# Loading x only in transposed layout, and making its centred rows with the first products on TensorE

## The edit

x is no longer loaded in natural layout. Each first product takes two weights side by side, `W_u` or `W_i` and a centred unit matrix, so that a pass writes 128 columns: the dense product and x with its row mean taken off. The weights are loaded once for 128 partitions, doubled by the host, and six of them are centred on VectorE before the first product. ScalarE copies the rows of x out of PSUM, VectorE scales and adds. The products go in ten groups of one chunk each; from the seventh on they reuse banks. `xT` is loaded in three parts of 256, 512 and 512 KB. The second sweep's result is no longer centred by row sums, but copied.

```diff
-W_USER, W_ITEM, W_L1_0, W_L1_1, W_L1_2, W_SELF, W_NEIGH, W_UNIT = range(8)
+W_USER, W_CENTRE, W_ITEM, W_L1_2, W_SELF, W_NEIGH, W_L1_0, W_L1_1, W_UNIT = range(9)
+N_CENTRED = 6
-E_ORDER = [1, 5, 6, 2, 3, 7, 8, 4, 9]
+E_ORDER = [0, 5, 1, 6, 2, 7, 3, 8, 4, 9]
+XT_PARTS = [slice(0, C), slice(C, 3 * C), slice(3 * C, 5 * C)]
...
+        dense_banks = [b[:].rearrange("p (t w d) -> p t w d", w=2, d=D) for b in
+                       acc_next + [nat_banks[0], nat_banks[1]] + tr + acc_next + [nat_banks[0], nat_banks[1]]]
... SyncE
-            sp.dma_start(w_sb[0:D], weights).then_inc(weights_loaded, 16)
-            sp.dma_start(w_sb[D:P], weights).then_inc(weights_loaded, 16)
-            for h in range(2):
-                sp.dma_start(xT_sb[:, h * HALF * D:(h + 1) * HALF * D], xT[:, h * HALF * D:(h + 1) * HALF * D]).then_inc(xT_loaded[h], 16)
-            for part, rows in x_parts:
-                sp.dma_start(part, x[:, rows, :]).then_inc(x_loaded, 16)
+            sp.dma_start(w_sb[:], weights).then_inc(weights_loaded, 16)
+            for part, cols in zip(xT_loaded, XT_PARTS):
+                sp.dma_start(xT_sb[:, cols], xT[:, cols]).then_inc(part, 16)
...
-                elif b["slot"] in X_SLOTS:
-
-                    sp.wait_ge(x_copied, 2)
... ScalarE
+            for g, c in enumerate(E_ORDER):
+                act.wait_ge(dense_done, g + 1)
+                x_at = 0 if c * TC >= USERS // P else 1
+                nc.scalar.copy(feat[X_BUF][:, c * TC:(c + 1) * TC, :], dense_banks[g][:, :, x_at, :]).then_inc(x_copied, 1)
... TensorE
+            pe.wait_ge(weights_centred, 1)
+            for g in range(NC // 2):
+
+                if g in (0, 1, 3):
+                    pe.wait_ge(xT_loaded[(g + 1) // 2], 16)
+                if g >= 3:
+
+                    pe.wait_ge(e_ready, 2 * (g - 3) + 2)
+                for q in range(TC):
+                    for h in range(2):
+                        part = slice(h * D, h * D + D)
+                        first = W_USER if (h * NC // 2 + g) * TC < USERS // P else W_CENTRE
+                        last = nc.tensor.matmul(dense_banks[2 * g + h][:, q, :, :], xT_sb[part, (g * TC + q) * P:(g * TC + q + 1) * P],
+                                                w_sb[part, first:first + 2, :].rearrange("p w d -> p (w d)"), start=True, stop=True)
+                        if q == TC - 1:
+                            last.then_inc(dense_done, 1)
...
+                if k == first_turn:
+
+                    pe.wait_ge(e_ready, 6)
... VectorE, results of the second sweep
-                    centre(src)
+
+                    link(V.tensor_copy(h1[:], src))
+                    spread()
... VectorE, start
+            dve.wait_ge(weights_loaded, 16)
+            centred = w_sb[:, 0:N_CENTRED, :]
+            link(V.tensor_reduce(w_sum[:], centred, AX.X, ALU.add))
+            V.scalar_tensor_tensor(centred, w_sum[:].unsqueeze(2).to_broadcast([P, N_CENTRED, D]), -1.0 / D,
+                                   centred, ALU.mult, ALU.add).then_inc(weights_centred, 1)
...
+            for g, c in enumerate(E_ORDER):
+                rows = slice(c * TC, (c + 1) * TC)
+                x_at = 0 if c * TC >= UT else 1
+
+                dve.wait_ge(x_copied, g + 1)
+                link(V.tensor_tensor(h0[:], dense_banks[g][:, :, 1 - x_at, :], bcast4(dg_sb[:, rows]), ALU.mult))
+                V.tensor_tensor(feat[OPERAND[0]][:, rows, :], h0[:], feat[X_BUF][:, rows, :], ALU.add).then_inc(e_ready, 1)
+                dve.wait_ge(e_ready, g + 1)
```

More of the change, by code:

```diff
@@ L14 @@
 SLOTS = 18
-X_SLOTS = (16, 17)
 BLOCK = TC * C
@@ L66, with e_known_for @@
 HALF = NT // 2
-E_GROUPS = [range(0, 8), range(HALF, HALF + 8), range(8, 16), range(HALF + 8, HALF + 16), range(16, HALF), range(HALF + 16, NT)]
-E_ORDER = [1, 5, 6, 2, 3, 7, 8, 4, 9]
-def e_groups_of(j):
-    return max(g for g, tiles in enumerate(E_GROUPS) for t in range(j * TC, (j + 1) * TC) if t in tiles) + 1
+E_ORDER = [0, 5, 1, 6, 2, 7, 3, 8, 4, 9]
+XT_PARTS = [slice(0, C), slice(C, 3 * C), slice(3 * C, 5 * C)]
+def e_known_for(j):
+    return E_ORDER.index(j) + 1
 HELD_COLUMNS = 2
@@ L121, in plan @@
         rows = [r for r in EARLY if i in EARLY[r]]
-        natural = [j for j in (E_ORDER if i == 0 else range(NC)) if j not in rows]
+        natural = [j for j in ([5, 1, 6, 2, 7, 3, 8, 4, 9] if i == 0 else range(NC)) if j not in rows]
         starts = {1 + 4 * q: r for q, r in enumerate(rows)}
@@ L192, in plan @@
     for k, b in enumerate(bufs):
-        slot = min(range(SLOTS), key=lambda q: (-1 if q in X_SLOTS else -2) if held[q] is None else bufs[held[q]]["last"])
+        slot = min(range(SLOTS), key=lambda q: -1 if held[q] is None else bufs[held[q]]["last"])
         b["slot"], b["before"] = slot, held[slot]
@@ L199, in plan, with layers_kernel @@
     return steps, bufs, turns, ends
-def layers_kernel(nc, out, Anat, At, x, xT, weights, vecs, diag, par, eye):
+def layers_kernel(nc, out, Anat, At, xT, weights, vecs, diag, par, eye):
     f32 = mybir.dt.float32
@@ L272, in layers_kernel @@
     rowsum_of_buf = {steps[k]["buf"]: q for k, q in rowsum_number.items()}
+    first_turn = min(k for k, st in enumerate(steps) if st["part"] == TURN)
     turned_use = {st["turn"]: k for k, st in enumerate(steps) if st["source"] == "turned"}
@@ L298, in layers_kernel @@
         acc_sb = [sb(f"acc_sb{q}", [P, C]) for q in range(2)]
-        w_sb = sb("weights_sb", [P, 8, D])
+        w_sb = sb("weights_sb", [P, 9, D])
+        w_sum = sb("weight_sums", [P, N_CENTRED])
         v_sb = sb("vectors_sb", [P, 5, D])
@@ L322, in layers_kernel @@
         acc_next = [ps(f"acc_next{q}", [P, C]) for q in range(2)]
-        nat = [ps(f"nat{q}", [P, 2, TC, D]) for q in range(2)]
+        nat_banks = [ps(f"nat{q}", [P, C]) for q in range(2)]
+        nat = [b[:].rearrange("p (a t d) -> p a t d", a=2, d=D) for b in nat_banks]
         tr = [ps(f"transposed{q}", [P, C]) for q in range(2)]
@@ L328, in layers_kernel @@
         inputs_loaded = sem("inputs_loaded")
-        x_loaded = sem("x_loaded")
-        xT_loaded = [sem(f"xT_loaded{h}") for h in range(2)]
+        xT_loaded = [sem(f"xT_loaded{h}") for h in range(3)]
+        weights_centred = sem("weights_centred")
         weights_loaded = sem("weights_loaded")
@@ L352, in layers_kernel @@
         out_stored = sem("out_stored")
-        N_INPUTS = 4
+        scales_loaded = sem("scales_loaded")
+        N_INPUTS = 2
         def bcast4(ap):
@@ L402, in _ @@
         def _(act):
-            act.dma_start(dg_sb[:], diag).then_inc(inputs_loaded, 16)
-            act.dma_start(par_sb[:], par).then_inc(inputs_loaded, 16)
+            act.dma_start(dg_sb[:], diag).then_inc(scales_loaded, 16)
+            act.dma_start(par_sb[:], par).then_inc(scales_loaded, 16)
             act.dma_start(eye_sb[:], eye).then_inc(inputs_loaded, 16)
             act.dma_start(v_sb[:], vecs).then_inc(inputs_loaded, 16)
+            for g, c in enumerate(E_ORDER):
+                act.wait_ge(dense_done, g + 1)
+                x_at = 0 if c * TC >= USERS // P else 1
+                nc.scalar.copy(feat[X_BUF][:, c * TC:(c + 1) * TC, :], dense_banks[g][:, :, x_at, :]).then_inc(x_copied, 1)
             for t in range(len(turns)):
@@ L485, in _ @@
                     pe.wait_ge(x_ready, known)
-                if s == 0 and part == THIS and e_groups_of(st["J"]) > e_known:
-                    e_known = e_groups_of(st["J"])
+                if s == 0 and part == THIS and e_known_for(st["J"]) > e_known:
+                    e_known = e_known_for(st["J"])
                     pe.wait_ge(e_ready, e_known)
+                if k == first_turn:
+                    pe.wait_ge(e_ready, 6)
                 if st["source"] == "turned":
@@ L698, in finish @@
                 dve.wait_ge(x_ready, n + 1)
-            dve.wait_ge(inputs_loaded, 16 * N_INPUTS)
+            dve.wait_ge(weights_loaded, 16)
[3 more added lines that the diff above has]
+                                   centred, ALU.mult, ALU.add).then_inc(weights_centred, 1)
+            dve.wait_ge(weights_centred, 1)
+            dve.wait_ge(scales_loaded, 32)
             link(V.tensor_tensor(pp_sb[:], par_sb[:, 0:4:2], par_sb[:, 1:4:2], ALU.mult))
@@ L705, in _ @@
             link(V.tensor_scalar(dg_sb[:, UT:NT], dg_sb[:, UT:NT], pp_sb[:, 1:2], None, ALU.mult))
[L706 to L728, removed]
+            for g, c in enumerate(E_ORDER):
[5 more added lines that the diff above has]
+                dve.wait_ge(e_ready, g + 1)
+            dve.wait_ge(inputs_loaded, 16 * N_INPUTS)
             link(V.tensor_reduce(s4[:, 0:1], v_sb[:, V_B2, :], AX.X, ALU.add))
@@ L776 @@
     L3 = a["L3_gnn_W"]
-    weights = np.ascontiguousarray(np.stack([
-        a["L0_gnn_W_u"], a["L0_gnn_W_i"], a["L1_gnn_W0"].T, a["L1_gnn_W1"].T, a["L1_gnn_W2"].T,
-        L3[:, :D].T, L3[:, D:].T, np.eye(D, dtype=np.float32)], axis=1))
+    unit = np.eye(D, dtype=np.float32)
```

(4 more changed lines are left out.)

## What the kernel has to compute

```python
x = layernorm(x + L0(x))
# L0: nu = 2048 user rows, the rest are item rows
u = par_u[0] * par_u[1] * (diag_u[:, None] * ego_u @ W_u) + ego_u
i = par_i[0] * par_i[1] * (diag_i[:, None] * ego_i @ W_i) + ego_i
e = concatenate([u, i])
h = adj @ (adj.T @ e)
L0 = (h - mean(h)) * rsqrt(var(h) + 1e-5) * gamma + beta + x
# later layers: three products with w = adj * adj and a weight each;
# A @ x and a row sum; (adj @ x) / (rowsum(adj) + 1) and a weight
```

## Where the time went without the edit

| what | value |
|---|---|
| time of the profiled execution | 1333.62 us |
| span of its profile | 1331.7 us |
| TensorE (PE) busy | 1312.5 us, 99% |
| VectorE (DVE) busy | 451.8 us, 34% |
| ScalarE (ACT) busy | 449.6 us, 34% |
| read from memory | 481.29 MB |
| DMA rate, second to thirteenth of 40 slices | 420 to 422 GB/s |
| longest chain of waits, by engine | PE 91%, DMA 6%, issue 1%, SyncE's queue 1% |
| PEclk, granted TensorE clock | 9 in all 40 slices (0.999 of full speed on the mean) |

### Profiler output for the unedited kernel

One profiled execution on the slowest core, in us unless ns is written; L12 is line 12 of the kernel. 1 busy time (PEld: TensorE's weight loads), 2 busy tenths in 40 slices (PEclk: granted clock), 3 DMA queues, 4 the chain that ended last, 5 costly groups with the idle time before them and its releaser, 6 DMA issues.

```text
span 1331.7 us, 15342 instructions
## 1 busy us (share of the span) xinstructions
PE 1312.5 (99%) x6512; PEld 516.9 (39%) x6512; DVE 451.8 (34%) x669; ACT 449.6 (34%) x373; POOL 50.7 (4%) x55
## 2 busy tenths in 40 slices
PE   7999999999999999999999999999999999999997
PEld 4343444433333333444334444333333444433332
DVE  6777667754222232110011010132111533211323
ACT  1121211212344489655566564045573000000000
POOL 0000000011000000000000000000000000000001
PEclk9999999999999999999999999999999999999999
DMA  9999999999999999998799995899749999979996
GB/s 380 421 421 421 421 421 422 421 420 421 421 421 422 420 406 422 334 324 312 256 377 351 318 325 191 310 422 360 257 160 389 421 392 314 321 252 368 421 420 252
DMA packets 72323, 483.60 MB, mean 363 GB/s; under 512 B 12992, under 2 KB 13248, under 8 KB 13760
## 3 DMA queue, kind: packets, MB, share of 16 engines
q1 hardware_dynamic: 66400, 481.06, 91.9%
q10 hardware_dynamic: 5856, 1.56, 0.5%
HBM read 481.29 MB, written 1.31 MB: 362 GB/s over the span
## 4 chain that ended last, share of the span: by engine, by line
PE 91%; DMA 6%; issue 1%; SPq 1%; DVE 0%; POOLq 0%; POOL 0%; DVEq 0%
PE acc L532 42%; PE acc_next L521 26%; PE acc_next L532 18%; DMA slot<-in_A_natural 4%; DMA slot<-in_A_transposed 2%; PE nat L547 2%; PE transposed L506 2%; SPq L399 1%; PE transposed L570 0%; PE transposed L559 0%; POOLq L284 0%; SPq L386 0%; POOL row_rstd L455 0%; SPq L384 0%; SPq L382 0%
## 5 line engine op out<-in xcount | busy, mean ns | idle before, releaser
L532 PE MATMUL acc<-slot,features 128*64 128x512 f32 x2720 | 625.2, 596 | 5.1 <-DMA slot<-in_A_natural 5.1
L432 ACT ACTIVATE slot<-slot 128x2048 f32<-128x2048 f32 x210 | 394.4, 1905 | 353.7 <-PE acc L532 139.9
L521 PE MATMUL acc_next<-slot,features 128*128 128x512 f32 x792 | 346.2, 595 | 0.0
L532 PEld LDWEIGHTS acc<-slot,features 128*64 128x64 f32 x2720 | 186.2, 137 | 356.4 <-issue 346.5
L532 PE MATMUL acc_next<-slot,features 128*64 128x512 f32 x1144 | 266.2, 593 | 0.0
L521 PEld LDWEIGHTS acc_next<-slot,features 128*128 128x128 f32 x792 | 148.5, 190 | 186.2 <-issue 181.6
L627 DVE TENSOR_TENSOR acc_sb<-acc,partial 128x512 f32<-128x512 f32 x47 | 32.5, 691 | 457.3 <-issue 201.2
L653 DVE TENSOR_REDUCE rowsums_then_x3T<-slot 128x4 f32<-128x2048 f32 x81 | 180.4, 2280 | 7.1 <-DMA slot<-in_A_natural 6.4
L532 PEld LDWEIGHTS acc_next<-slot,features 128*64 128x64 f32 x1144 | 80.6, 137 | 157.8 <-issue 155.0
L420 ACT ACTIVATE partial<-transposed 128x512 f32<-128x512 f32 x76 | 44.7, 594 | 210.1 <-PE transposed L506 210.1
L455 POOL TENSOR_TENSOR row_rstd<-row_square_sum,minus_half 128x4 f32<-128x4 f32 x50 | 50.4, 1008 | 1277.6 <-DVE row_square_sum L599 1277.6
(11 more groups left out here) (58 smaller groups left out, 214.1 us busy)
## 6 DMA issues: line engine op xcount, KB each, us to landing
slot<-in_A_transposed SPq DMA_DIRECT2D x375, 1024.0 KB, 10.3
slot<-in_A_natural SPq DMA_DIRECT2D x81, 1024.0 KB, 27.2
partial<-in_xT SPq DMA_DIRECT2D x2, 640.0 KB, 5.5
out<-features ACTq DMA_DIRECT2D x10, 128.0 KB, 17.5
slot<-in_x SPq DMA_DIRECT2D x1, 1024.0 KB, 8.0
weights_sb<-in_weights SPq DMA_DIRECT2D x2, 128.0 KB, 2.9
slot<-in_x SPq DMA_DIRECT2D x1, 256.0 KB, 8.2
vectors_sb<-in_vecs ACTq DMA_DIRECT2D x1, 160.0 KB, 5.0
```

Of the source, the lines that this page charges most:

```text
L432: nc.scalar.activation(slot_sb[bufs[dst]["slot"]][:], source[:], ACT.Square).then_inc(squares_done, 1)
L521: last = nc.tensor.matmul(bank[:], feats[:, st["J"] * TC + q, low:low + 2, :].rearrange("p b d -> p (b d)"), a[:, q, :], start=NEXT in fir ...
L532: last = nc.tensor.matmul(bank[half, :], x_op[:, st["J"] * TC + q, :], a[:, q, :], start=part in first and q < 2, stop=ends_here and q >= 2)
```

## Timing with the edit

Run time stayed within half a per cent, down by 0.23%.

| | before | after |
|---|---|---|
| time, median (lowest to highest), us | 1333.70 (1333.37 to 1334.07), 12 runs | 1330.64 (1329.92 to 1331.10), 12 runs |
| profiled execution, us | 1333.62 | 1329.92 |
| span of its profile, us | 1331.7 | 1327.8 |
| TensorE busy, us | 1312.5 | 1309.8 |
| read from memory, MB | 481.29 | 480.01 |

The ratio is 0.9977 with a 95% interval of 0.9969 to 0.9985: 3.1 us faster. The profiled execution of after is the fastest of its twelve, so the two spans differ by 3.9 us where the medians differ by 3.06; a time read in this trace can lie some tenths early.

What follows compares the result with a forecast made beforehand. The stage was taken as bound by its loads, DMA full at 421 GB/s with TensorE waiting for blocks; 1.278 MB less gives 3.0 us, the start hidden in 5.1 us of waits: 1333.66 - 3.0 = 1330.6 us, range 1329.6 to 1332.2.

Steps and rivals of the forecast that it cites:

- What bounds the stage: From 34 to 100 us loads bind: DMA share 1.01 at 421 GB/s, TensorE waiting 5.1 us for blocks of A.
- The size of the sum: In the load stream, net 1.278 MB less at 421 GB/s brings every later block 3.0 us earlier.
- When the first sweep begins: First products begin at about 6.3 us, last 9.2 to 10.9, end at 15.5 to 17.2; sweep 0 to 1.5 later.
- That VectorE keeps pace with the first products: During the first products VectorE needs two operations of 0.42 us per chunk, about 0.95 with gaps, and keeps pace.
- That TensorE's start doesn't matter within its waits: The 5.1 us of waits cover a first sweep 0 to 1.5 us later and the 3.0 us gain.
- What VectorE saves is off the path: VectorE's saved copies of x and centring in the second sweep are off the path.
- The way to a slower end: 128-column passes over 64 rows take twice 0.115 us, sweep begins 8.9 us late at 24.7: 1337.5 us; slower 0.05.

## Looking back

### Why the prediction was right, and which step of it missed

The main cause of the 3.1 us (1333.70 to 1330.64 us) is that the 1280 KB of x in natural layout are no longer in the stream of loads ahead of the blocks of A. With these bytes alone loaded again, unused, and all other work as changed, the kernel took 1333.70 us. With them alone left out of the kernel before (x replaced by a constant) it took 1330.34 us, even though its first sweep began at 17.59 us, later than the 15.77 us of the kernel before.

The forecast was 1330.6 us, faster by over 0.2% at a chance of 0.66; measured were 1330.64 us and 0.23%.

- **What bounds the stage: right.** The forecast said that the stage is bound by its loads, with the DMA engines full at 421 GB/s and TensorE waiting for blocks. After the change the rate from 34 to 100 us is again 421 GB/s and TensorE waits 5.2 us for blocks, against 5.1. A resource that stays full while the kernel gets faster, with the same waits on it, is the one that set the pace. By the Trainium skill, "DMA: Bandwidth & Descriptors", section "Where 436 GB/s comes from", the ports into SBUF end at about 435 GB/s. The 421 of this trace lie just under that.
- **The size of the sum: right.** The forecast put 1.278 MB less at 421 GB/s, 3.0 us. The profiles read 481.29 and 480.01 MB, and the medians differ by 3.06 us; that the forecast time is met to 0.04 us is luck, as the interval of the ratio is 1.1 us wide to either side. The two profiled executions differ by 3.9 us in span, but the one of after is the fastest of its twelve. With the sweep held back by 40 products the profiled execution (1330.61 us) was near the median, and its last long wait for a block came 2.87 us earlier than in the kernel before. SyncE also issues the first block earlier, at 2.58 us instead of 4.21. No part of the gain was seen to come from that: with x's bytes put back this issue began at 3.57 us, 0.64 us earlier than in the kernel before, and the time was the same, 1333.70 us.
- **When the first sweep begins: wrong, without effect.** The forecast said 15.5 to 17.2 us; it was 12.26. Two terms failed. The first products were to begin at 6.3 us and began at 4.89, as soon as VectorE had centred the weights. And a pass was to take 0.115 to 0.136 us all through, as in the kernel before, whereas it took 0.130 us in the first group of 16, 0.120 in the second, 0.088 in the third and 0.066 and 0.073 in the last two.
- **That VectorE keeps pace with the first products: wrong by 1.0 us, without effect.** TensorE waited 0.40 us for it before the last group of products and 0.60 us at the second step of the sweep.
- **That TensorE's start doesn't matter within its waits: right, and measured; the size of the waits was too small.** With the sweep held back to 18.07 us by products that nothing reads, the time stayed 1330.64 us and the waits for blocks fell from 5.2 to 2.2 us. Held back by 3.69 us more, to 21.76 us, it was 1332.17 us. The forecast took the listed waits of the kernel before, 5.1 us, as all that a late start could use up; by that sum a sweep that begins at 21.76 us, 5.99 us later than before, ends at 1334.5 us. Measured were 2.4 us less. Of these 1.05 us are the sweep's first step (1.94 us instead of 2.99). The rest, about 1.3 us, agrees with what the list leaves out of its eight waits: in the changed kernel a step that waited for its block began 2.47 us after the one before, with 0.54 listed, and steps that don't wait follow each other after 1.72, so that wait cost 0.75 us. Against the changed kernel the whole delay was 9.5 us, and 7.5 to 8.0 of it were absorbed.
- **What VectorE saves is off the path: not contradicted, not tried by itself.** TensorE has no wait for VectorE in either kernel in the second sweep; the bytes account for the gain without it.
- **The way to a slower end** (passes twice as long, the sweep beginning at 24.7 us, 1337.5 us) did not come about. Twice the columns did not double a pass, 0.130 us in the first group against 0.115 before. Its weight load took 0.112 us (1.79/16) and before 0.110 (3.52/32), so a pass of 64 columns had been about as long as its weight load already; this is read from the rows and was not tried. Another one did when the products were made in passes of 64 columns: the sweep began at 22.35 us with a slow first step, and the kernel took 1334.25 us, which gives the gain away. So the wide passes earn nothing by being early, but with the products made in 64-column passes the change would have been worth nothing.

### What to carry to other kernels

Where the DMA engines are full early (here 400 GB/s and more from 5 us on in the kernel before) and compute waits for them, a byte taken out ahead of the stream is worth its time at the stream's rate (here 1.28 MB, 3 us) and an earlier start of the compute is worth nothing. The waits of the engine that is held up are a budget: a later start costs nothing up to their sum and shows beyond it, so add them up before fearing, or praising, a change of the start. Take the distance between the starts of two steps and not the listed idle time: here 5.8 us were listed behind the start of the sweep, and 7.5 to 8.0 us were absorbed. When two explanations predict the same gain, put back the bytes alone and the delay alone.

### What was not expected of the hardware

Passes of 128 columns went from 0.130 to 0.057 us (9.55/168, the 84 products added). In the changed kernel the fast ones begin with the group at 9.71 us, 4.8 us after the first product; in the kernel with 40 products added, where TensorE waited 0.53 us for xT before the second group, only with the group at 12.62 us, 7.6 us after the first. Passes of 64 columns stayed at 0.115 us to the end, for 8.8 us in the kernel before and for 17.3 us in the variant with 64 columns. The weight loads of the first group, before, and of the first and of a later group in the changed kernel:

```profile
7.01 3.52 PEld L470 LDWEIGHTS acc<-weights_sb,partial 64*128 64x128 f32 x32 [7.01 <-issue]
4.89 1.79 PEld L471 LDWEIGHTS acc_next<-weights_sb,partial 64*128 64x128 f32 x16 [4.89 <-DVE weights_sb L710]
9.60 0.97 PEld L471 LDWEIGHTS acc_next<-weights_sb,partial 64*128 64x128 f32 x16
```

A load fills most of a pass, and it gets faster together with the passes: 0.110, 0.112 and 0.061 us. The sweep's first step, which is the same work everywhere, took 1.94 us where it followed passes of 128 columns without a wait, and 2.99, 2.97 and 3.53 us after passes of 64 in three kernels. The granted clock in the profile reads 1.00 in all these stretches and so doesn't show a cause. By the Trainium skill, "TensorE: Matmul & The Clock Gate", Part 1, the engine starts at 1.2 GHz and goes to 2.4 after sustained work. The passes of 128 columns agree with that in size; the passes of 64, kept up longer, did not get faster here. Why is open.

A fall did show in the records where x's bytes were put back. The granted clock of that kernel by stretch (length, TensorE busy, granted clock, DMA share, GB/s), around its wait of 2.22 us for the first block:

```profile
13.00:15.00 2.00, 0.33 (x2) 1.00 1.02 430
15.00:17.00 2.00, 2.00 (x8) 0.62 1.01 426
17.00:19.00 2.00, 2.00 (x10) 0.52 1.03 434
19.00:21.00 2.00, 1.63 (x11) 1.00 0.99 414
```

After TensorE had been idle, the clock of the stretch from 17 to 19 us was near half (1.2 of 2.4 GHz), and the step that began at 14.67 us took 2.90 us instead of 1.94; from 19 us on it reads 1.00 again. It cost nothing, since blocks were still awaited afterwards.
